# Sandwich layer on eight cores: later units' inputs turned by transposing DMAs, w1 prepared ahead of the first unit

**Trace summary.** One profiled execution on the slowest core, in us unless ns is written; L12 is line 12 of the kernel. 1 busy time (PEld: TensorE's weight loads), 2 busy tenths in 40 slices (PEclk: granted clock), 3 DMA queues, 4 the chain that ended last, 5 costly groups with the idle time before them and its releaser, 6 DMA issues.

```text
span 2252.0 us, 32511 instructions; the slowest of 8 cores (2245.3 to 2252.0 us)
## 1 busy us (share of the span) xinstructions
PE 2144.9 (95%) x10828; PEld 1031.6 (46%) x10828; DVE 1323.3 (59%) x2097; ACT 816.9 (36%) x1016; POOL 358.3 (16%) x776
## 2 busy tenths in 40 slices
PE   4689999999999999999999999999999999999997
PEld 3455444444444444444444444444444444444443
DVE  7826784755647575564748466574747556473403
ACT  6777515042332515233241514324250423324230
POOL 1200212121111212121121202012121211111100
PEclk9889999999999999999999999999999999999999
DMA  8757314031321304132220413121140413122010
GB/s 253 225 178 227 120 38 141 29 135 44 109 70 59 120 29 140 42 109 76 91 79 29 150 38 119 60 103 66 49 139 29 141 38 113 66 73 69 38 56 38
DMA packets 57572, 209.82 MB, mean 93 GB/s; under 512 B 6296, under 2 KB 6462, under 8 KB 57152
## 3 DMA queue, kind: packets, MB, share of 16 engines
q1 hardware_dynamic: 57408, 207.74, 27.3%
HBM read 169.96 MB, written 37.75 MB: 92 GB/s over the span
## 4 chain that ended last, share of the span: by engine, by line
PE 72%; DVE 17%; issue 8%; ACT 2%; DVEq 1%; DMA 0%; POOL 0%; SPq 0%; ACTq 0%; POOLq 0%
PE pb L507 38%; PE pc L525 22%; PE pc L481 5%; PE pb L463 3%; DVE u L969 2%; PE pt L429 2%; PE pt L422 2%; DVE raw L917 2%; DVE raw L919 2%; DVE pool L1036 2%; DVE pool L1034 2%; DVE u L984 1%; DVE n2fm L900 1%; DVE xs L1021 1%; DVE u L963 1%
## 5 line engine op out<-in xcount | busy, mean ns | idle before, releaser
L507 PE MATMUL pb<-n2fm,w1r 128*128 128x512 bf16 x4096 | 905.8, 380 | 24.8 <-DVE n2fm L900 18.4
L525 PE MATMUL pc<-w2r,gel 128*128 128x512 fp8e4 x4096 | 914.9, 379 | 0.0
L507 PEld LDWEIGHTS pb<-n2fm,w1r 128*128 128x128 fp8e4 x4096 | 400.5, 98 | 509.4 <-issue 37.9
L525 PEld LDWEIGHTS pc<-w2r,gel 128*128 128x128 bf16 x4096 | 395.9, 98 | 456.3 <-issue 0.6
L740 ACT ACTIVATE gel<-pb,b1col,a1col 128x512 bf16<-128x512 f32 x512 | 397.0, 776 | 531.2 <-PE pb L507 530.9
L714 ACT ACTIVATE pool<-pool,rsn 128x1024 f32<-128x1024 f32 x128 | 157.9, 1234 | 707.4 <-POOL rsn L331 707.4
L326 POOL TENSOR_SCALAR te<-mv 128x1 f32<-128x1 f32 x256 | 77.9, 304 | 1795.0 <-DVE mv L923 1757.7
L329 POOL TENSOR_TENSOR rsn<-te,mhalf 128x1 f32<-128x1 f32 x256 | 186.8, 730 | 38.5 <-POOL te L326 1.2
L1034 DVE TENSOR_TENSOR pool<-pc,a2rep 128x1024 f32<-128x1024 f32 x64 | 78.1, 1220 | 167.6 <-PE pc L525 167.3
L1013 DVE TENSOR_TENSOR pool<-pc,n1tm 128x1024 f32<-128x1024 f32 x64 | 78.3, 1224 | 146.4 <-PE pc L481 145.8
L900 DVE COPY n1fm<-pt 128x1024 bf16<-128x1024 bf16 x60 | 41.5, 691 | 205.8 <-PE pt L422 205.7
(11 more groups left out here) (119 smaller groups left out, 1282.1 us busy)
## 6 DMA issues: line engine op xcount, KB each, us to landing
w1r<-scr_w SPq DMA_DIRECT2D x128, 512.0 KB, 3.3
xs<-x SPq DMA_DIRECT2D x64, 512.0 KB, 7.0
out<-xs SPq DMA_DIRECT2D x64, 512.0 KB, 2.7
xl<-x SPq DMA_DIRECT2D x60, 512.0 KB, 5.4
gel<-w SPq DMA_DIRECT2D x32, 512.0 KB, 6.9
wst<-w SPq DMA_DIRECT2D x24, 512.0 KB, 5.8
scr_w<-xs SPq DMA_DIRECT2D x8, 512.0 KB, 6.4
pool<-w SPq DMA_DIRECT2D x8, 512.0 KB, 5.1
```

The costliest lines, as they stand in the source:

```text
L507: mm = e.matmul(pb[hb % 2][:, :], w[:, k * 512 + hbq * 128:k * 512 + (hbq + 1) * 128], n2fm[:, k * T:(k + 1) * T], start=(k == 0), stop=(k ...
L525: mm = e.matmul(pcm[m % 2][:, ng * 512:(ng + 1) * 512], gel[:, hb * T + m * 128:hb * T + (m + 1) * 128], w2r[:, hb * H + ng * 512:hb * H + ...
```

**Timings so far.**

| what | before |
|---|---|
| time, median of 3 runs | 2254.1 us |
| time of the profiled execution | 2253.53 us |
| span of the profiled core (slowest of 8) | 2252.0 us |
| PE busy, share of the span | 2144.9 us, 95% |
| DVE busy | 1323.3 us, 59% |
| ACT busy | 816.9 us, 36% |
| POOL busy | 358.3 us, 16% |
| DMA, mean | 93 GB/s |
| chain that ended last | PE 72%, DVE 17%, issue 8% |

**Computes.**

```python
# x: [16, 4096, 1024] float32
def attn(x):                                   # linear recurrence over the 4096 rows
    Bu = einsum('blh,pht->blpt', x, B_mat)     # P = 256, t = 2
    ...
    _, xs = associative_scan(_binary_operator, (M_exp, F_mat), axis=1)
    ys = xs[..., P:, :]
    Cy = einsum('blpt,hpt->blht', ys, C_mat)
    return Cy[..., 0] - Cy[..., 1] + x * D_vec

def ffn(x):
    bw1 = mean(abs(w1), axis=1, keepdims=True) * sign(w1)   # [4096, 1024]
    h = gelu(einsum('bsd,hd->bsh', x, bw1) + b1)
    bw2 = mean(abs(w2), axis=1, keepdims=True) * sign(w2)   # [1024, 4096]
    return einsum('bsh,dh->bsd', h, bw2) + b2

x = x + layernorm(attn(layernorm(x)))
x = x + layernorm(ffn(layernorm(x)))
```

**Change tried.** The transposes `t1` and `t3` of all units but the first leave TensorE, and with them VectorE's copies out of PSUM. SyncE issues a transposing DMA per tile instead, from `n1tm` or `n2tm` straight into `n1fm` or `n2fm` (128 by 1024 elements of 2 bytes, 256 KB). The consumers wait on the DMA's semaphores. In a steady unit four `turn1` and four `turn3` stand behind the last load of w1, and the first two `b_group`s stand four groups later in `ffn2`'s second tile. For the first unit all 32 tiles of w1 are prepared ahead of `ffn1`, and w2's 32 tiles follow one per group in it.

```diff
+            def turn1(w, i):
+                e.wait_ge(act_done, A_["ap", 1, w, i])
+                if i == 0:
+                    e.wait_ge(pe_done, E_["bu", w - 1, 3])
+                e.dma_start(out=n1fm.ap().rearrange("q (k j) -> q k j", k=8)[:, :, i * 128:(i + 1) * 128],
+                            in_=n1tm[:, i * H:(i + 1) * H], transpose=True).then_inc(d_t1, 16)
+            def turn3(v, m):
+                e.wait_ge(act_done, A_["ap", 2, v, m])
+                if m == 0:
+                    e.wait_ge(pe_done, E_["f1", v - 1, 31])
+                e.dma_start(out=n2fm.ap().rearrange("q (k j) -> q k j", k=8)[:, :, m * 128:(m + 1) * 128],
+                            in_=n2tm[m % 2][:, :], transpose=True).then_inc(d_t3[m % 2], 16)
...
# SyncE, steady unit u (v = u + 1, w = u + 2)
                 for p in range(8, 11):
                     load_w1(8 * u + p)
+                    turn1(w, 0)
+                    turn1(w, 1)
+                    turn3(v, 0)
+                    turn3(v, 1)
+                    turn1(w, 2)
+                    turn1(w, 3)
+                    turn3(v, 2)
                 store(u, 0)
                 if v < NU:
                     load_xs(v, 3)
+                    turn3(v, 3)
                 store(u, 1)
...
# TensorE
                 elif b == 0:
-                    e.wait_ge(dve_done, V_["evac", "t1", v, 3])
+                    e.wait_ge(d_t1, 64 * v)
...
-                if hb == 0:
-                    e.wait_ge(dve_done, V_["evac", "t3", u, 3])
+                if hb == 0 and u == 0:
+                    e.wait_ge(dve_done, V_["evac", "t3", 0, 3])
+                elif hb == 0:
+                    e.wait_ge(d_t3[0], 32 * u)
+                    e.wait_ge(d_t3[1], 32 * u)
...
-                pump(2 if hb % 4 == 0 else 1)
+                pump(1)
...
                     for hb in range(32):
                         ffn2(u, m, hb)
                         if w < NU:
-                            if m == 0 and hb in (4, 10, 16, 22):
-                                t1(w, (4, 10, 16, 22).index(hb))
-                            if m == 1 and hb in (4, 16):
-                                b_group(w, (4, 16).index(hb))
+                            if m == 1 and hb in (8, 20):
+                                b_group(w, (8, 20).index(hb))
                             if m == 2 and hb in (4, 16):
                                 b_group(w, 2 + (4, 16).index(hb))
-                        if v < NU:
-                            if m == 1 and hb == 24:
-                                t3(v, 0)
-                            if m == 2 and hb in (10, 24):
-                                t3(v, 1 + (10, 24).index(hb))
-                            if m == 3 and hb == 8:
-                                t3(v, 3)
...
# VectorE, steady unit
-                    for i in range(4):
-                        n1fm_in(w, i)
-                        dterm(w, i)
                 ev(u, 0)
                 if w < NU:
+                    for i in range(4):
+                        dterm(w, i)
                     umul(w, 0)
...
-                    n2fm_in(v, 0)
...
-                    n2fm_in(v, 1)
...
-                    n2fm_in(v, 2)
...
-                    n2fm_in(v, 3)
```

More of the change, by code:

```diff
@@ L19 @@
 NSLOT = 7
-NEARLY = 24
 SCRATCH = 1024
@@ L142, in build_program @@
         d_st = [sem(f"d_st{r}") for r in range(NSLOT)]
+        d_t1 = sem("d_t1")
+        d_t3 = [sem(f"d_t3{r}") for r in range(2)]
         E_, V_, A_, G_ = Tally(), Tally(), Tally(), Tally()
@@ L269, in sp_program @@
                     load_w1((36, 39, 44, 49, 54, 59).index(j) + 3)
-                if j == 35 and NU > 1:
+                if j == 38 and NU > 1:
                     load_xl(1, 2)
-                if j == 36 and NU > 1:
+                if j == 39 and NU > 1:
                     load_xl(1, 3)
+                if j in (40, 41, 45, 46) and NU > 1:
+                    turn1(1, (40, 41, 45, 46).index(j))
                 if j in (45, 46, 47) and NU > 1:
@@ L282, in sp_program @@
                 load_xl(2, 3)
+                turn1(2, 0)
+                turn1(2, 1)
+            if NU > 1:
+                turn3(1, 0)
+                turn3(1, 1)
+            if NU > 2:
+                turn1(2, 2)
+                turn1(2, 3)
+            if NU > 1:
+                turn3(1, 2)
             store(0, 0)
@@ L285, in sp_program @@
                 load_xs(1, 3)
+                turn3(1, 3)
             store(0, 1)
@@ L308, in sp_program @@
                     load_w1(8 * u + p)
+                if w < NU:
+                    turn1(w, 0)
+                    turn1(w, 1)
+                if v < NU:
+                    turn3(v, 0)
+                    turn3(v, 1)
+                if w < NU:
+                    turn1(w, 2)
+                    turn1(w, 3)
+                if v < NU:
+                    turn3(v, 2)
                 store(u, 0)
@@ L585, in pe_program @@
             c_tile(0, 3)
-            pump(1)
+            pump(2)
             t3(0, 0)
+            pump(3)
             t3(0, 1)
-            pump(NEARLY - 23)
+            pump(3)
             t3(0, 2)
+            pump(2)
             t3(0, 3)
@@ L595, in pe_program @@
                 ffn1(0, hb)
-                pump(2 if hb % 4 == 0 else 1)
+                pump(1)
                 if NU > 1:
-                    if hb in (8, 9, 13, 14):
-                        t1(1, (8, 9, 13, 14).index(hb))
                     if hb in (15, 16, 18, 20):
@@ L615, in pe_program @@
                     if NU > 2:
-                        if m == 1 and hb in (4, 10, 20, 28):
-                            t1(2, (4, 10, 20, 28).index(hb))
                         if m == 2 and hb in (4, 16):
@@ L621, in pe_program @@
                             b_group(2, 2 + (0, 12).index(hb))
-                    if NU > 1:
-                        if m == 2 and hb in (10, 24):
-                            t3(1, (10, 24).index(hb))
-                        if m == 3 and hb in (6, 20):
-                            t3(1, 2 + (6, 20).index(hb))
             for u in range(1, NU):
@@ L723, in n2 @@
             def n2(v, m):
[L724 to L727, removed]
+                if m >= 2 and v >= 1:
+                    e.wait_ge(d_t3[m % 2], 32 * v - 16)
+                elif v >= 2:
+                    e.wait_ge(d_t3[m % 2], 32 * (v - 1))
+                elif m >= 2:
+                    e.wait_ge(pe_done, E_["t3", 0, m - 2])
+                elif v == 1:
+                    e.wait_ge(pe_done, E_["t3", 0, m + 2])
                 apply(2, v, m, n2tm[m % 2][:, :], slot(v, m))
@@ L777, in act_program @@
             mixed(0, 1)
-            pump(1)
+            pump(3)
             mixed(0, 2)
             n2(0, 0)
-            pump(1)
             mixed(0, 3)
             n2(0, 1)
-            pump(NEARLY - 23)
+            pump(3)
             n2(0, 2)
+            pump(3)
             n2(0, 3)
+            pump(2)
             for hb in range(32):
-                if hb == 0:
-                    pump(2)
                 gelu(0, hb)
-                if hb:
-                    pump(2 if hb % 4 == 0 else 1)
+                pump(1)
                 if NU > 1:
@@ L935, in stats1 @@
                     stats(1, v, i, xl[k % 2])
-            def n1fm_in(v, i):
-                evac(n1fm.ap().rearrange("q (k j) -> q k j", k=8)[:, :, i * 128:(i + 1) * 128], "t1", v, i)
             def n2fm_in(v, m):
-                if m == 0 and v >= 1:
-                    e.wait_ge(pe_done, E_["f1", v - 1, 31])
                 evac(n2fm.ap().rearrange("q (k j) -> q k j", k=8)[:, :, m * 128:(m + 1) * 128], "t3", v, m)
             def dterm(v, i):
-                e.wait_ge(pe_done, E_["t1", v, i])
+                if v == 0:
+                    e.wait_ge(pe_done, E_["t1", 0, i])
+                elif i == 0:
+                    e.wait_ge(d_t1, 64 * v)
                 e.tensor_tensor(n1tm[:, i * H:(i + 1) * H], drep[:, :], n1tm[:, i * H:(i + 1) * H], M).then_inc(dve_done, 1)
@@ L1196, in dve_program @@
             if NU > 1:
-                n1fm_in(1, 0)
                 stats1(1, 2)
-                n1fm_in(1, 1)
             wabs(36)
@@ L1203, in dve_program @@
             wabs(38, 40)
-            if NU > 1:
-                n1fm_in(1, 2)
             wabs(42)
             if NU > 1:
-                n1fm_in(1, 3)
                 for i in range(4):
@@ L1268, in dve_program @@
             out(0, 0)
+            ev(0, 1)
             if NU > 2:
                 for i in range(4):
-                    n1fm_in(2, i)
                     dterm(2, i)
-            ev(0, 1)
             if NU > 2:
@@ L1276, in dve_program @@
             if NU > 1:
-                n2fm_in(1, 0)
                 x1(1, 3)
@@ L1282, in dve_program @@
                 tail(2, 0)
-            if NU > 1:
-                n2fm_in(1, 1)
             ev(0, 2)
@@ L1288, in dve_program @@
                 tail(2, 1)
```

(4 more changed lines are left out.)

**After the run.** Change in run time: -2.3%.

| what | before | after |
|---|---|---|
| time, median | 2254.0 us | 2200.4 us |
| ratio, 95% interval | | 0.9768 [0.9748, 0.9787] |
| profiled execution | 2253.5 us | 2200.5 us |
| span of the profiled core | 2252.0 us | 2198.8 us |
| DVE busy | 1323.3 us | 1245.2 us |

The kernel is 2.3% faster. The last three rows, read from the timelines of all cores, split the result: 70.5 us are gained behind the start of the first unit's second layer, and 16.5 us are lost ahead of it.

What follows compares the result with a forecast made beforehand. TensorE was taken to bound the steady units; 54 us of transposes, 18 us of boundary waits and 2.5 us for an n1fm copy made about 75 us off 2254.0 us, forecast 2180 us, range 2160 to 2300.

Steps and rivals of the forecast that it cites:

- main term: TensorE's stream, steady units: 120 groups of 8 transposes leave it, 0.45 us each, 54 us gained.
- The wait at each unit's boundary: Next unit's first layer no longer waits 1.20 us for VectorE's last copy of n2fm; 15 boundaries, 18 us gained.
- one wait of 2.5 us for a copy of `n1fm`: TensorE's 2.5 us once lost to a copy of n1fm goes too, making the sum about 75 us.
- The landing of the DMAs: Second layer's first b_group, at 17.7 us: six transposing DMAs in series, 1.65 us each, land in 10 us; no wait.
- The rival: Transposing at a quarter of the load's rate: 22 us lost in 14 units, near 2485 us; slower by over 2%: 0.25.
- zero for the new preparation of the weights: Preparation of the weights: counted zero, as total work stays and a filled early gap may be paid back in later loads.

**Why the forecast was right in its main term and 20 us short.**

The forecast was 2180 us within 2160 to 2300, faster by over 2%; measured were 2200.4 us.

**The main cause: the transposes left TensorE's stream, which bounds the steady units.** The forecast took 0.45 us for a group of eight and 120 groups, 54 us. With 108 groups of transposes put back into the steady units, turning a constant that nobody reads and waiting for nothing, the changed kernel went from 2200.5 to 2249.0 us: 0.45 us a group, while DMAs still fed every consumer. This term was right in size and in cause.

**The wait at each unit's boundary.** The next unit's first layer had waited for VectorE's last copy into `n2fm`. The forecast counted 15 waits of 1.2 us, 18 us; the trace before has 13 behind the first unit's second layer, 17.5 us together, and after the change none is left. A steady unit takes 124.62 in place of 129.26 us. With the groups and one wait of 2.5 us for a copy of `n1fm` the forecast's sum was 75 us. From the first unit's second layer to the end 70.5 us were measured, and the traces add up to it: 116 groups (four of the 120 lie ahead of that point) make 52.2 us, the 13 waits 17.5 us, the copy of `n1fm` 2.5 us, less one new wait of 1.7 us. With the later units' transposing DMAs alone, the weights in their old order, the kernel took 2181.4 us.

**The landing of the DMAs.** No row of the kernel before showed a transposing DMA. The forecast put 1.65 us on each at the rate of a plain load, six in series in 10 us, against 17.7 us until the first reader. The reader came after 17.70 us (by the forecast's rows a matmul takes 0.2157 us, not 0.2155, which changes nothing), and six took 12 us, with some 5 us to spare. That 12 is close to 10 was luck: each DMA took 3.1 to 4.5 us to land, two to three times the forecast's figure, and six of those in series would have come after the reader; but SyncE issued each before the one ahead had landed, an overlap that the forecast did not count on. The rival, a quarter of the load's rate and 22 us lost in each of 14 units, did not occur: in 13 of them TensorE does not wait for a transposing DMA, and in the first it waits 1.7 us. The Trainium skill, page "VectorE: DVE Perf Modes", section "The three transpose paths", lists 1309 ns for a DMA's turn of 128 by 128 and 390 ns for TensorE's. Neither figure prices this case: eight such blocks landed together in 3.3 to 3.9 us, not in eight times the one, and cost TensorE's stream 0.45 us, not eight times the other.

**The step that failed: zero for the new preparation of the weights.** The forecast said that its total work stays and that an early gap filled may be paid back. It cost 16 to 19 us: the first unit's second layer starts at 263.0 us in place of 246.5, and with the old order put back, and unit 1's recurrence transposes on TensorE with it, the kernel took 2181.4 us in place of 2200.5. The first unit's first layer starts 12.4 us later, as eight more tiles of w1 go ahead of it. That should have come back, with eight tiles fewer inside the layer. It did not, because the layer now uses w2's tiles one per group with four buffers to load into, and VectorE's and SyncE's fixed orders did not follow. Sums that free buffers stood on VectorE behind statistics of an x tile not yet loaded, behind the wait for unit 1's turns, and behind products that TensorE makes later; loads went out late, and TensorE waited 22 us for them (median of cores) where no core had waited more than 2.5 us before. Moving five sums forward on VectorE alone gave 2189.6 us; moving SyncE's loads and unit 1's turns as well gave 2185.9 us, with the second layer starting at 246.3 us on the median core, as in the kernel before (on the slowest at 252.8 us). So the preparation of w1 ahead was near neutral on the median core once the orders followed it; its timing against the fixed orders of two other engines is what the forecast left out. In that last kernel 7.7 us of these waits were left (median), part of them behind unit 1's own turns, which land later among the loads; the share of that contention stays open.

**What to carry to other kernels.**

When one engine runs without gaps, price what leaves it by the distance between starts in its timeline, and then check for each new supplier when its last piece lands against when the first reader comes. When a change alters how fast one engine consumes a ring of buffers, go through the order of every engine that frees or refills that ring: a release that stands behind an unrelated wait stalls the reader like a slow transfer, and shows up as a wait for a DMA.

**What the hardware showed that was not expected.**

**A transposing DMA holds the issuing engine longer.** On the profiled core SyncE took at least 1.23 us to issue a turn (one transposing DMA) of 256 KB (medians of 60 each 1294 ns for `n1fm`, 1232 ns for `n2fm`), and 326 ns (median) for a w1 load of 512 KB. A turn landed in 3.3 (`n2fm`) or 3.9 us (`n1fm`; medians), where the w1 load took 4.0 us: from issue to landing it moved half the bytes in nearly the same time. The Trainium skill, page "Advanced Engine Details and Errata", section "X-Bar Transpose (TRN2)", calls transposing DMAs as fast as regular ones; these landing times do not show that, but no run here issued them close enough to measure a rate. The profile counts 6,296 packets under 512 bytes before and 133,016 after, so each of the 120 turns made 1056 of them:

```profile
DMA packets 184283, 241.14 MB, mean 110 GB/s; under 512 B 133016, under 2 KB 133182, under 8 KB 183872
```

**Waiting cost more than the wait.** In a stretch of the first layer with waits of 5.60, 2.40 and 4.78 us the granted clock averaged 0.83 of full speed (0.96 in the same stretch of the profiled core before): TensorE ran part of it at the lower of its two levels, 1.2 GHz in place of 2.4. These rows of stretches (start and end, length, busy us and instructions of PE, PEld, DVE, ACT and POOL, PEclk, DMA share, GB/s) are of the changed kernel; the second is the 5 us right behind the wait of 5.60 us that ended at 203.28, with the clock at 0.50, the third the 5 us after it, with the clock full again:

```profile
200.00:240.00 40.00, 29.53 (x135) 16.79 (x136) 21.07 (x30) 14.93 (x26) 0.00 (x0) 0.83 0.45 145
204.00:209.00 5.00, 5.00 (x16) 2.42 (x15) 0.19 (x1) 1.19 (x2) 0.00 (x0) 0.50 0.18 75
209.00:214.00 5.00, 4.21 (x24) 2.17 (x22) 4.94 (x8) 3.24 (x6) 0.00 (x0) 1.00 0.30 72
```

The eight products at 205.01 held the stream for 3.42 us, to the next start at 208.43, where a group of the same kind took 1.72 us at 194.07. All of unit 1's products with Bu, three of whose four groups stand right behind such waits, show it too: 522 ns a matmul in the mean, where it was 379 ns before and their siblings in the other units still take 381 ns.

```profile
L505 PE MATMUL pc<-n1fm,cB 128*128 128x512 bf16 x32 | 11.4, 522 | 0.0
```
